# Node stage of a two-layer graph kernel: first product over groups of 512 rows, and the second aggregate copied into the bank by ScalarE in odd steps

## The diff under test

The first product (psT, psH) now works on groups of 512 rows: in an even step TensorE forms output features 0 to 127 of the two steps' rows, in the odd step features 128 to 255, each with 6 matmuls of 512 columns where there were 12 of 256. The transposes of h0 are made in the same way, half the features of 512 rows in a step. The split halves lie in four slots each in the room of the edge stages' weights (hiC, loC, hiD, loD), and h0 is made six steps ahead, not three. In odd steps ScalarE copies the second aggregate into the bank psK[1] ahead of the second product, which then adds onto it; in even steps VectorE still adds it afterwards. The order of operations within a step is new on TensorE, ScalarE and VectorE.

```diff
--- before.py
+++ after.py
@@ -114,11 +114,11 @@
         sdif = sb("sdif", [P, HC])
 
         xg = sb("xg", [P, XC, TG * D])
-        sb("gap1", [P, 8])
-        hiA = sb("hiA", [P, 2, W2], F32R)
-        loA = sb("loA", [P, 2, W2], F32R)
-        hiB = sb("hiB", [P, 2, W2], F32R)
-        loB = sb("loB", [P, 2, W2], F32R)
+        sb("gap", [P, 8])
+        hiA = sb("hiA", [P, 2, D], F32R)
+        loA = sb("loA", [P, 2, D], F32R)
+        hiB = sb("hiB", [P, 2, D], F32R)
+        loB = sb("loB", [P, 2, D], F32R)
         same = sb("same", [P, 2, P], F32R)
         junk = sb("junk", [P, P])
         dup = sb("dup", [P, 2])
@@ -165,6 +165,11 @@
         psM = [ctx.enter_context(nc.psum_tensor(f"psM{i}", [P, W2], F32)) for i in range(NBK)]
         psS = ctx.enter_context(nc.psum_tensor("psS", [P, W2], F32))
         psH, psK = [psM[0], psM[1]], [psM[2], psM[3]]
+
+
+        split_hi = basis_hi[:, :, :].rearrange("p k n -> p (k n)")[:, 0:8 * W2].rearrange("p (s w) -> p s w", w=W2)
+        split_lo_ = basis_lo[:, :, :].rearrange("p k n -> p (k n)")[:, 0:8 * W2].rearrange("p (s w) -> p s w", w=W2)
+        hiC, loC, hiD, loD = split_hi[:, 0:4], split_lo_[:, 0:4], split_hi[:, 4:8], split_lo_[:, 4:8]
         y_even = psM[4]
         cmv = psS[:, 0:4].rearrange("p (r c) -> p r c", c=2)
 
@@ -221,6 +226,7 @@
         c_lo2 = sem("c_lo2")
         c_m2 = sem("c_m2")
         c_t2 = sem("c_t2")
+        c_k = sem("c_k")
         c_v = sem("c_v")
         c_st = sem("c_st")
         c_mv = sem("c_mv")
@@ -430,7 +436,8 @@
                     if ran(g, NG) and not (isinstance(g, int) and g < AS):
                         after(sp, c_m1, 2 * (g - AS) + 2)
                         load_a1(g, k % AS)
-                        after(sp, c_t2, 2 * (g - AS) + 2)
+                        after(sp, c_t2, g - AS + 1)
+                        after(sp, c_k, g - AS + 1)
                         load_a2(g, k % AS)
                     if ran(g - 6, NG):
                         store(g - 6, (k + 4) % XC)
@@ -637,61 +644,59 @@
             def nodes_c(it):
                 for k in range(TA):
                     q = TA * it + k
+                    h = k % 2
                     if ran(q + 2, NQ):
-                        pe.wait_ge(c_h0, q + 3)
-                        after(pe, c_hi, q + 1)
-                        after(pe, c_lo, q + 1)
-                        if isinstance(q, int) and q == -2:
-                            pe.wait_ge(e[1]["lo"], ET)
-                        for kh in range(KH):
-                            for j in range(2):
-                                c = (kh * 2 + j) * P
-                                last = pe.matmul(psT[k % 2][:, c:c + P],
-                                                 h0[:, (k + 2) % HD, j * D + kh * P:j * D + (kh + 1) * P], ident[:],
-                                                 start=(c == 0), stop=True, is_transpose=True, skip_group_check=True)
-                        last.then_inc(c_tr, 1)
-                    if ran(q + 1, NQ):
                         if isinstance(q, int) and q < 2:
                             pe.wait_ge(e[1]["comb"], CH * ET)
                             pe.wait_ge(e[1]["init"], 2 * ET)
-                        pe.wait_ge(c_hi, q + 2)
-                        pe.wait_ge(c_lo, q + 2)
-                        after(pe, c_hi2, q)
-                        after(pe, c_lo2, q)
-                        s = (k + 1) % 2
-                        for nh in range(KH):
-                            o = psH[s][:, nh * 2 * P:(nh + 1) * 2 * P]
-                            for kh in range(KH):
-                                c = kh * 2 * P
-                                for w, h in ((loop_hi, hiA), (loop_hi, loA), (loop_lo, hiA)):
-                                    pe.matmul(o, w[:, 0, kh, nh * P:(nh + 1) * P], h[:, s, c:c + 2 * P],
-                                              start=(nh == 0 and kh == 0 and w is loop_hi and h is hiA), stop=False,
-                                              skip_group_check=True)
-                        if (k + 1) % 2 == 0:
-                            pe.wait_ge(c_a1[(k + 1) // 2 % AS], 16 * (TA // 8 * it + (k + 1) // 8 + 1))
-                        a = a1[:, (k + 1) // 2 % AS, half(k + 1)]
-                        for nh in range(KH):
-                            for j in range(2):
-                                c = (nh * 2 + j) * P
-                                last = pe.matmul(psH[s][:, c:c + P], a[:, j * D + nh * P:j * D + (nh + 1) * P], ident[:],
-                                                 start=False, stop=True, is_transpose=True, skip_group_check=True)
+                        pe.wait_ge(c_hi, q - h + 4)
+                        pe.wait_ge(c_lo, q - h + 4)
+                        after(pe, c_hi2, q + 1)
+                        after(pe, c_lo2, q + 1)
+                        n = 0
+                        for kh in range(KH):
+                            u = (k + 2) // 2 * 2 + kh
+                            for w, t in ((loop_hi, hiC), (loop_hi, loC), (loop_lo, hiC)):
+                                pe.matmul(psH[h][:], w[:, 0, kh, h * P:(h + 1) * P], t[:, u % 4],
+                                          start=(n == 0), stop=False, skip_group_check=True)
+                                n += 1
+                        if h == 0:
+                            pe.wait_ge(c_a1[(k + 2) // 2 % AS], 16 * (TA // 8 * it + (k + 2) // 8 + 1))
+                        for j in range(TG):
+                            last = pe.matmul(psH[h][:, j * P:(j + 1) * P],
+                                             a1[:, (k + 2) // 2 % AS, j * D + h * P:j * D + (h + 1) * P], ident[:],
+                                             start=False, stop=True, is_transpose=True, skip_group_check=True)
                         last.then_inc(c_m1, 1)
+                    if ran(q + 4, NQ):
+                        pe.wait_ge(c_h0, q - h + 6)
+                        after(pe, c_hi, q + 3)
+                        after(pe, c_lo, q + 3)
+                        if isinstance(q, int) and q == -4:
+                            pe.wait_ge(e[1]["lo"], ET)
+                        for j in range(TG):
+                            last = pe.matmul(psT[h][:, j * P:(j + 1) * P],
+                                             h0[:, ((k + 4) // 2 * 2 + j // 2) % HD,
+                                                j % 2 * D + h * P:j % 2 * D + (h + 1) * P], ident[:],
+                                             start=(j == 0), stop=True, is_transpose=True, skip_group_check=True)
+                        last.then_inc(c_tr, 1)
                     if ran(q, NQ):
                         if isinstance(q, int) and q == 0:
                             pe.wait_ge(s_loop_hi, 2)
                             pe.wait_ge(s_loop_lo, 2)
-                        pe.wait_ge(c_hi2, q + 1)
-                        pe.wait_ge(c_lo2, q + 1)
+                        pe.wait_ge(c_hi2, q - h + 2)
+                        pe.wait_ge(c_lo2, q - h + 2)
                         after(pe, c_v, q - 1)
-                        s = k % 2
-                        for j in range(2):
-                            o = psK[s][:, j * D:(j + 1) * D]
+                        if h == 1:
+                            pe.wait_ge(c_k, TA // 2 * it + k // 2 + 1)
+                        for r in range(2):
+                            o = psK[h][:, r * D:(r + 1) * D]
                             for nh in range(KH):
-                                c = (nh * 2 + j) * P
-                                for h, w in ((hiB, loop_hi), (hiB, loop_lo), (loB, loop_hi)):
-                                    last = pe.matmul(o, h[:, s, c:c + P], w[:, 1, nh, :],
-                                                     start=(j == 0 and nh == 0 and h is hiB and w is loop_hi),
-                                                     stop=(j == 1 and nh == KH - 1 and h is loB), skip_group_check=True)
+                                u = k // 2 * 2 + nh
+                                c = (2 * h + r) * P
+                                for t, w in ((hiD, loop_hi), (hiD, loop_lo), (loD, loop_hi)):
+                                    last = pe.matmul(o, t[:, u % 4, c:c + P], w[:, 1, nh, :],
+                                                     start=(h == 0 and r == 0 and nh == 0 and t is hiD and w is loop_hi),
+                                                     stop=(r == 1 and nh == KH - 1 and t is loD), skip_group_check=True)
                         last.then_inc(c_m2, 1)
 
             node_loop(pe, nodes_c)
@@ -823,34 +828,41 @@
             def nodes_c(it):
                 for k in range(TA):
                     q = TA * it + k
-                    if ran(q + 2, NQ):
-                        act.wait_ge(c_tr, q + 3)
-                        after(act, c_m1, q + 1)
-                        act.activation(hiA[:, k % 2], psT[k % 2][:], ACT.Relu).then_inc(c_hi, 1)
+                    h = k % 2
```

(79 more changed lines are left out.)

## What the kernel has to compute

```python
def _rgcn_layer(h, basis, comp, loop_w, bias, src, dst, etypes, enorm):
    hsrc = h[src]
    coef = comp[etypes]
    msg = jnp.zeros_like(hsrc)
    for b in range(basis.shape[0]):
        msg = msg + coef[:, b:b + 1] * (hsrc @ basis[b])
    msg = msg * enorm
    agg = jax.ops.segment_sum(msg, dst, num_segments=h.shape[0])
    return agg + bias + h @ loop_w

h_init = relu(layernorm(x))
h = jax.nn.relu(_rgcn_layer(h_init, basis1, comp1, loop_w1, bias1, src, dst, etypes, enorm))
h = jax.nn.relu(_rgcn_layer(h, basis2, comp2, loop_w2, bias2, src, dst, etypes, enorm))
h = h + h_init
out = x + ((h - mean(h)) * rsqrt(var(h) + 1e-5) * ln_g + ln_b)
```

## Baseline

| what | value |
|---|---|
| measured time | 2358.14 us, median of 3 (2354.74 to 2358.42) |
| profiled execution | 2355.6 us, span 2353.5 us |
| busy share of the span | PE 97%, weight load 85%, VectorE 82%, ScalarE 48%, GpSimd 54% |
| node stage | from slice 28 of the profile's 40 (58.8 us each) to the end of the span |
| busy in 1800 to 2300 us (500 us) | PE 500.00, weight load 497.33, VectorE 495.44, ScalarE 429.85, GpSimd 418.05 us |
| granted TensorE clock there, DMA share | 1.00, 0.81 |

### One profiled run, no edit

The page is one execution under the profiler, slowest core; times in us unless marked ns, Lnnn a source line. Parts: engine busy times, 40 slices in busy tenths (PEclk is TensorE's granted clock), DMA queues, the critical chain, the costliest instruction groups (busy, mean ns, idle before and its releaser), DMA issues.

```text
span 2353.5 us, 50011 instructions
## 1 busy us (share of the span) xinstructions
PE 2273.5 (97%) x13524; PEld 1994.0 (85%) x13524; DVE 1932.1 (82%) x5816; ACT 1140.8 (48%) x2664; POOL 1276.3 (54%) x999
## 2 busy tenths in 40 slices
PE   4999989999999979999999999998999999999996
PEld 3888877888888858888888888888999999999996
DVE  4777777777777767777777777778999999999997
ACT  3333333333333332222222222227888888888886
POOL 3224555444444424444444444435888888888887
PEclk9999999999999989999999999999999999999998
DMA  9996777667633334444444445436877888788884
GB/s 342 409 403 198 214 195 205 213 215 247 190 86 73 87 73 87 86 87 87 88 89 89 89 89 143 89 83 205 282 278 279 284 281 278 278 277 281 283 284 142
DMA packets 187551, 452.42 MB, mean 192 GB/s; under 512 B 23850, under 2 KB 95306, under 8 KB 187462
## 3 DMA queue, kind: packets, MB, share of 16 engines
q1 hardware_dynamic: 134470, 396.21, 48.1%
q0 software_dynamic: 50272, 52.68, 14.9%
q10 hardware_dynamic: 2720, 2.62, 0.3%
HBM read 259.02 MB, written 192.42 MB: 192 GB/s over the span
## 4 chain that ended last, share of the span: by engine, by line
PE 32%; DVE 23%; issue 8%; POOL 1%; DVEq 0%; DMA 0%; ACT 0%; POOLq 0%; ACTq 0%
PE psM L623 29%; DVE cst L1149 6%; DVE dst_row L1127 5%; DVE psM L1118 5%; DVE dst_row L1134 2%; DVE psS L1160 2%; PE psT L573 1%; DVE loA L886 1%; DVE loB L886 1%; DVE cnr L1140 1%; PE psS L586 0%; PE psS L584 0%; PE psM L667 0%; DVE cnr L1143 0%; PE psM L692 0%
## 5 line engine op out<-in xcount | busy, mean ns | idle before, releaser
L989 DVE SCALAR_TENSOR_TENSOR xg<-psM,cw,xg 128x256 f32<-128x256 f32 x1568 | 684.5, 478 | 324.7 <-PE psM L623 324.3
L623 PE MATMUL psM<-basis_hi,hiA 128*128 128x512 f32 x1960 | 792.8, 404 | 26.0 <-DVE loA L886 26.0
L623 PE MATMUL psM<-basis_hi,loA 128*128 128x512 f32 x1960 | 775.9, 396 | 0.0
L623 PE MATMUL psM<-basis_lo,hiA 128*128 128x512 f32 x1960 | 773.9, 395 | 0.0
L493 POOL DMA_INDIRECT agg<-magg,sidx x156 | 247.4, 1586 | 635.2 <-ACT magg L770 403.6
L623 PEld LDWEIGHTS psM<-basis_hi,hiA 128*128 128x128 f32 x1960 | 370.4, 189 | 95.5 <-issue 31.5
L623 PEld LDWEIGHTS psM<-basis_hi,loA 128*128 128x128 f32 x1960 | 369.7, 189 | 86.3
L623 PEld LDWEIGHTS psM<-basis_lo,hiA 128*128 128x128 f32 x1960 | 371.7, 190 | 65.6
L739 ACT ACTIVATE xg<-psM,cw 128x256 f32<-128x256 f32 x392 | 164.9, 472 | 367.1 <-DVE xg L1099 221.7
L550 POOL TENSOR_TENSOR xg<-dst_row,xg 128x512 f32<-128x512 f32 x196 | 253.2, 1292 | 130.9 <-DVE dst_row L1134 130.8
L543 POOL TENSOR_TENSOR xg<-xg,b_bc 128x512 f32<-128x512 f32 x196 | 253.9, 1301 | 1.0 <-ACT dst_row L847 1.0
(11 more groups left out here) (100 smaller groups left out, 4260.2 us busy)
## 6 DMA issues: line engine op xcount, KB each, us to landing
xg<-in_x_dram SPq DMA_DIRECT2D x196, 512.0 KB, 5.5
agg<-agg_init SPq DMA_DIRECT2D x194, 512.0 KB
basis_raw<-agg SPq DMA_DIRECT2D x98, 512.0 KB, 6.5
dst_row<-agg SPq DMA_DIRECT2D x98, 512.0 KB, 4.1
out_dram<-xg SPq DMA_DIRECT2D x97, 512.0 KB, 4.8
pre_e<-xg SPq DMA_DIRECT2D x98, 128.0 KB, 3.9
xg<-pre_e SPq DMA_DIRECT2D x98, 128.0 KB, 3.3
dst_row<-in_dst_dram SPq DMA_DIRECT2D x10, 625.0 KB, 11.5
```

The lines of the kernel that those rows point to most:

```text
L623: last = pe.matmul(psM[b][:], h[:, k % 2, kh * P:(kh + 1) * P], w[:, kh, b * W2:(b + 1) * W2], start=(n == 0), stop=(n == 3 * KH - 1))
L989: dve.scalar_tensor_tensor(out=acc[:, s, j], in0=psM[b][:, j * D:(j + 1) * D], scalar=cw[:, s, n + 2:n + 3], in1=acc[:, s, j], op0=ALU.mul ...
```

## Expected

VectorE and TensorE were taken as nearly full, but a closed chain across engines as the new bound: about 7.75 us a pair against 7.51, so 98 times 0.2 us is 20 us, giving 2378 us, range 2350 to 2402 us.

## Timing with the edit

Change in run time: +2.1%.

The kernel after takes 2407.17 us (median of 4, 2403.05 to 2410.63), the kernel before 2357.72 us beside it: a ratio of 1.0212, with a 95% interval of 1.0193 to 1.0230. The change makes the kernel 49.5 us slower. The profiled execution took 2403.05 us, with a span of 2401.1 us against 2353.5 us before.

The account below looks back on a forecast made before the run.

Parts of the forecast that it names:

- That a closed chain would set the pace, and its stations: Node stage: even step's first product, through ScalarE and VectorE to the odd iteration's splits, closes on itself, about 7.75 us a pair.
- The length of the chain: 7.75 us: Node stage: stations from first product to the two splits, with hand-overs, about 7.75 us; a pair grows by about 0.2 us.
- the old pair: Node stage before the change: two steps, 7.51 us from one VectorE residual pass to the next but one; 98 such pairs.
- VectorE's wait for the square root in even steps, some 0.4 us: VectorE, iterations without an aggregate pass: nothing between statistics and the reciprocal that needs the square root, so some 0.4 us waiting.
- At most 0.2 us of a pair saved by the wide matmuls, and 7.25 us by busy time: TensorE, node stage: half as many, twice as wide matmuls save at most 0.2 us; by busy time alone a pair takes 7.25 us.
- the strongest case that the prediction gave for the other side: Node stage: chain has more slack than counted, TensorE alone paces at 7.25 us, time 2334 us; chance of faster 0.19.
- The copy on ScalarE: ScalarE, node stage: new copy of about 0.5 us per pair, a station of the chain between normalisation and square root.

## Afterwards

### Why the prediction had the direction and the cause, and missed the size

The forecast was 2378 us, within 2350 to 2402 us, and the kernel took 2407.2. The main cause of the slowdown is the order of the operations in the new pipeline, not the copy and not the wide product. In the kernel after, the first product of an even step waits for a split that VectorE makes last but one in the odd step ahead of it, and this split hangs, over evictions, normalisation, copy, square root, reciprocal, residual pass and statistics, on the first product of the even step before. This closed chain takes 7.94 us for most pairs of steps; with every eighth pair at about 8.2 us, the cause of which stays open, the average is 7.97, where the kernel before took 7.49: 0.48 us in each of 97 pairs are 47.0 of the 47.6 us between the profiled executions. With the transposes, their eviction and their split put ahead of the first product's, on the same work and with the copy and the wide product kept, the kernel took 2363.3 us in place of 2407.2.

**That a closed chain would set the pace, and its stations.** Right. The prediction named the chain station by station, and the timeline after shows just these, each released by the one before.

**The length of the chain: 7.75 us.** Here the size failed, and it is the step that put the time outside the range. The stations as the trace has them: first product with its transposes 2.06 us (predicted 2.0), two evictions 0.97 (0.96), normalisation 0.98 (1.0), copy 0.52 (0.5), square root up to the reciprocal 0.29 (0.26), reciprocal and shift 0.31 (0.3), residual pass up to the statistics 0.73 (0.7), statistics 0.67 (0.7), two splits 1.27 (1.3), and the hand-overs from the transposes to the eviction and from the split to the matmul 0.14 us, for which the sum, 7.72 us without them, left 0.03. Together 7.94. The terms that were short by most are the hand-overs (0.11 us) and the first product (0.06). Each error is small, but what counts is the chain less the old pair: 0.43 us, not the 0.24 that 7.75 leaves over the 7.51 us taken for the old pair. The prediction then rounded this to 0.2, which makes 20 us where the pairs cost 47.0: the averages, 7.97 and 7.49 us, lie a little further apart than the two pairs that it compared.

**Start and end of the stage.** Left out, and worth next to nothing: the first product started 0.4 us earlier (1599.63 against 1600.07 us), and what follows the last pair's first matmul took 1.1 us more.

**VectorE's wait for the square root in even steps, some 0.4 us.** It is there, 0.34 us in each pair. It was not a cost on top, as VectorE had room under the longer chain (busy for 458.88 of 500 us). When the chain was opened, it was the next limit: moving reciprocal and shift behind the residual pass as well, so that they no longer wait for it in even steps, took the time from 2363.3 to 2348.7 us.

**At most 0.2 us of a pair saved by the wide matmuls, and 7.25 us by busy time.** Too favourable, and the prediction named no row for the 0.2. Six matmuls of 512 columns take 1.40 us and twelve of 256 columns 1.42. With both changes of order, and so with no wait left on TensorE, the pair takes 7.42 us. So the strongest case that the prediction gave for the other side, 2334 us, was out of reach: that kernel took 2348.7 us. The Trainium skill, TensorE: Matmul & The Clock Gate, section Back-to-back issue gap, puts the distance of isolated matmuls at the columns over 2.4 GHz plus 2.5 ns, 216 ns for 512 columns and 109 ns for 256, so that the six matmuls left out in a step would save 15 ns, an estimate from that page's figure. The trace has 233 ns (1.40 us over 6) and 118 ns (1.42 over 12): somewhat more in both, and it agrees that the columns set the distance and that little is saved (0.02 us). For a stream of weight loads and matmuls the same section of the Trainium skill gives about 131 ns for 512 columns, which the 233 ns here do not bear out.

**The copy on ScalarE.** Right as one station of the chain, and no more than that. With the copy alone taken back the kernel took 2394.3 us, still 39 us above the kernel before. There VectorE's own aggregate pass is back in its place, and VectorE is busy for 442.25 of 450 us; whether the chain or VectorE's own round sets the pace of that kernel is not shown. With the copy issued behind the square root it took 2399.6 us; the reciprocal came 0.19 us earlier, but the copy then delayed the next eviction, and 0.13 us were given back.

### What to carry to other kernels

Where several engines run a software pipeline in fixed orders, look for the chain that leads from an operation to the same operation one round later, and add it up with its hand-overs: when it is longer than the busiest engine's round, as here with 7.94 us against some 7.5, taking work from that engine gains nothing. Ask for each product which operand is made last, and put that operand's transposes, eviction and split ahead of work that nobody waits for yet. A small difference between two long sums should carry a range as wide as the errors of all their terms together.

### What the runs showed of the hardware

Matmuls of 512 and of 256 columns run at the same rate per column here: 0.233 us each for the wide ones (1.40 us over 6), 0.118 for the narrow ones (1.42 over 12), with the clock granted in full. The wide first product needs 6 weight loads in a step where the narrow one needs 12, which leaves 26 of 32 in all. The weight load's busy share fell from 99.5% (497.33 of 500 us) in the kernel before to 91.7% (412.77 of 450 us) in the kernel with both changes of order, while TensorE had no idle time in it. The Trainium skill, Perfetto Trace Analysis, section Identifying the Most-Contended Engine, takes MFU and the weight load's busy share as the measures of TensorE's room, in place of the matmuls' busy share; by the weight load's share alone 8% would seem to be free here, and the trace shows none, since the columns set the pace.

The hand-overs from engine to engine in the chain took 0.04 us from the end of TensorE's last transpose to ScalarE's eviction and 0.10 us from the end of VectorE's split to the first matmul that needs it.
